# Four graph layers on one core: wave products in full float32, stacked taps, messages and row sums moved to earlier phases, another order

## The chip, the cores and the metric

The kernel runs on one core of a Trainium2 chip. The metric is device time in microseconds (us), the median of three runs. The five compute engines are named as the profile names them: PE is TensorE (PEld its weight loads), DVE is VectorE, ACT is ScalarE, POOL is GpSimd, SP is SyncE, which issues every transfer here. float32 operands are "f32" in the rows, the rounded form that TensorE reads in one pass is "fp32r".

## The reference, cut to what matters

128 graphs with 128 nodes and 128 features pass through four layers, each with a layer norm and a ReLU before it and a residual around it:

```python
h = relu(layernorm(x)); x = x + L0(h, adj)   # conv along the nodes + messages over exp(-dist)*adj, then a GRU
h = relu(layernorm(x)); x = x + L1(h, adj)   # adj @ (x@theta*norm) * norm, mixed with x@W_h by a sigmoid gate, ELU
h = relu(layernorm(x)); x = x + L2(h, adj)   # layernorm, x + relu(adj@h@W_rel + b + h@W_root)
h = relu(layernorm(x)); x = x + L3(h, adj)   # (eps*x + adj@x) @ W1, RMS norm, SiLU, @ W2
# in L0: a 1x1 convolution, batch norm, ReLU, then conv2 with 17 taps over the nodes, 128 -> 128 channels
# in L0: msg = relu(h @ w_msg.T + b_msg);  x_nmp = (exp(-dist) * adj) @ msg
# in L1: norm = (sum of each row of adj + 1e-6) ** -0.5
```

## The kernel before, in words

`graph_layers` holds one stream of instructions for each engine (`@block.tensor`, `@block.scalar`, `@block.vector`, `@block.gpsimd`, `@block.sync`). Nothing schedules at run time: each engine works through its stream in the order in which the code is written, and waits on semaphores (`wait_ge`). Graphs go in 32 groups of four (`PER = 4`, `GROUPS = 32`); a group's tile is 128 partitions by 4 x 128 elements.

A preparation and three phases follow each other. The preparation makes a table of sines and cosines on DVE (`table`), splits all weights into a high fp32r part and a low rest (`weights_hi`, `weights_lo`, `hom_het_hi`, `rel_root_hi` and their `lo`), and makes the Gram matrix of W1 (`make_gram`). PE's phase 1 begins when all of that is done (`PREPARED`, `gram_ready`, `act_setup`).

The 17-tap convolution is done by waves: activations and filters are transformed to 136 waves (`LENGTH`), multiplied wave by wave, and transformed back.

- **Phase 1** (`turn1`): for each group the first norm (`h0n`), a transpose, the 1x1 convolution (`conv1_scaled`), the waves of the activations (`spectrum`, lines 549 and 554) and the waves of four output channels' filters (`filters`, lines 541 and 568), where the 17 taps lie in 17 partitions.
- **Phase 2** (`turn2`): 34 steps of four waves. Each wave's slice of `spectrum` and `filters` is split into high and low parts (`xs_hi`, `ws_hi` on ACT, `xs_lo`, `ws_lo` on DVE, the negated part on ACT and POOL), then PE makes three fp32r products for each f32 product (`wave_products`, lines 498, 500, 502), and the result is stored to DRAM (`d_y`).
- **Phase 3** (`turn3`): all that is left of layer 0, and layers 1 to 3. It is a pipeline of 37 turns written out by hand: in a turn each engine works on up to six groups at once, and `t.back(k)` is the group that is k turns old. The order of these blocks in the code is the order on the engine.

A turn of phase 3 holds, among much else: the messages `h0 @ w_msg` (PE, with the bias on DVE, line 1311, and the ReLU on ACT, line 929), the sums of the adjacency's rows (ACT, line 927), `h1` split into `h1_hi` and `h1_lo` and multiplied with `theta` and `W_h` as three fp32r products each (`two_products`, lines 463 to 465), the same for `h2_col` with `W_rel` and `W_root`, and the norm `h2nn` as four DVE instructions (line 1286). The other products with weights (`split_product`) stay three fp32r products of 512 columns in both kernels.

## Time and profile before

| | |
|---|---|
| median of 3 runs | 1272.57 us (1272.54 to 1275.96) |
| the profiled execution | 1273.05 us, its span 1271.3 us |
| PE busy | 1131.6 us (89%) |
| DVE busy | 1124.3 us (88%) |
| ACT busy | 990.7 us (78%) |
| POOL busy | 663.1 us (52%) |
| mean granted TensorE clock | 0.970 |

The span runs from the first instruction to the last; what lies around it is 1.75 us. The shares are means over phases whose limits differ, so they don't tell which engine bounds a phase. A busy PE in these rows reaches to the modelled end of a matmul, some way past the time at which the next one can start, so the pace of PE is read from start to start.

### The profile page before, as it was taken

The numbers are of one execution on the slowest core, as the hardware profiler recorded it, in microseconds if no ns is written. First come the engines' busy times: TensorE is split into PE (matmuls) and PEld (weight loads), VectorE is DVE, ScalarE is ACT, GpSimd is POOL, SyncE is SP. The second block draws the span as 40 slices with busy tenths as digits, with TensorE's granted clock in tenths as the row PEclk, the third lists the DMA queues.
The fourth block names the chain that finished last, engine by engine and source line by source line (L and its number), as shares of the span: only waits on it lengthen the run. The fifth ranks groups of instructions, "written<-read, shape, count | busy, mean of one in ns | idle before, by whom it ended". The sixth has DMA issues, their size and how long they took to land.

```text
span 1271.3 us, 22776 instructions
## 1 busy us (share of the span) xinstructions
PE 1131.6 (89%) x7512; PEld 991.3 (78%) x7512; DVE 1124.3 (88%) x3102; ACT 990.7 (78%) x2222; POOL 663.1 (52%) x685
## 2 busy tenths in 40 slices
PE   3999955568799999999999999999999999999876
PEld 3888855457688888888888888888888888888765
DVE  5677778835899999999999999999999999999974
ACT  1466699955688888888888887888888888888664
POOL 1233255522466555555666666656555566665542
PEclk9799989979999999999999999999999999999987
DMA  2344423251111111122212111111112221210000
GB/s 98 100 146 148 137 59 92 85 156 50 44 43 51 52 51 52 51 58 74 63 51 60 51 51 51 52 51 52 51 51 62 69 65 52 59 43 26 9 17 17
DMA packets 56596, 81.02 MB, mean 64 GB/s; under 512 B 5120, under 2 KB 22528, under 8 KB 56480
## 3 DMA queue, kind: packets, MB, share of 16 engines
q1 hardware_dynamic: 56480, 79.58, 20.4%
q8 instruction: 60, 0.98, 0.3%
q14 instruction: 56, 0.46, 0.1%
HBM read 53.87 MB, written 25.69 MB: 63 GB/s over the span
## 4 chain that ended last, share of the span: by engine, by line
DVE 43%; PE 19%; ACT 18%; POOL 11%; issue 7%; DMA 1%; SPq 0%; DVEq 0%; POOLq 0%; ACTq 0%
PE bank L446 8%; DVE h2nn L1286 5%; ACT xs_hi L797 4%; POOL masked L1415 4%; ACT h L899 4%; DVE hom L1340 3%; DVE h1n L1273 3%; POOL norm_scale L1430 3%; POOL x_h L1423 2%; PE bank L452 2%; DVE norm_stats L1154 2%; PE bank L568 2%; DVE candidate L1165 2%; PE bank L541 2%; DVE mix L1116 2%
## 5 line engine op out<-in xcount | busy, mean ns | idle before, releaser
L446 PE MATMUL bank<-weights,silu 128*128 128x128 f32 x1024 | 142.5, 285 | 7.1 <-DVE silu L1177 6.3
L446 PEld LDWEIGHTS bank<-weights,silu 128*128 128x128 f32 x1024 | 131.1, 198 | 15.4 <-issue 7.8
L1392 POOL TENSOR_TENSOR perceptron<-perceptron,rms_wide 128x512 f32<-128x512 f32 x32 | 47.2, 1475 | 107.2 <-ACT perceptron L842 107.2
L1286 DVE TENSOR_SCALAR h2nn<-h,norm2b_moments,norm2b_scale 128x128 f32<-128x128 f32 x128 | 97.5, 822 | 0.2 <-POOL norm2b_scale L1437 0.2
L933 ACT ACTIVATE h<-bank 128x512 f32<-128x512 f32 x32 | 19.1, 597 | 99.4 <-PE bank L452 99.4
L1397 POOL TENSOR_SCALAR norm_scale<-norm_moments 128x4 f32<-128x4 f32 x32 | 14.7, 461 | 136.5 <-DVE norm_moments L1172 136.5
L446 PEld LDWEIGHTS bank<-weights,h 128*128 128x128 f32 x512 | 64.6, 197 | 26.3 <-issue 25.1
L446 PE MATMUL bank<-weights,h 128*128 128x128 f32 x512 | 72.0, 285 | 14.5 <-ACT perceptron L886 9.7
L1379 POOL TENSOR_SCALAR ws_lo<-ws_lo 128x256 fp32r<-128x256 f32 x34 | 55.3, 1625 | 53.5 <-DVE ws_lo L1095 53.5
L1452 POOL TENSOR_TENSOR x_b<-x,rows 128x512 f32<-128x512 f32 x32 | 41.5, 1297 | 70.2 <-DVE result L1303 70.2
L498 PE MATMUL bank<-ws_hi,xs_hi 128*128 128x256 f32 x134 | 41.2, 307 | 40.7 <-POOL ws_lo L1379 39.4
L1415 POOL TENSOR_TENSOR masked<-masked,adj 128x512 f32<-128x512 f32 x32 | 55.8, 1744 | 28.7 <-ACT masked L905 28.7
L498 PEld LDWEIGHTS bank<-ws_hi,xs_hi 128*128 128x128 f32 x134 | 26.2, 196 | 46.3 <-DVE xs_lo L1098 46.1
L1370 POOL TENSOR_SCALAR norm_scale<-norm_moments 128x4 f32<-128x4 f32 x32 | 7.3, 228 | 98.4 <-DVE norm_moments L1071 98.4
L1403 POOL TENSOR_TENSOR h_less_n<-h,candidate 128x512 f32<-128x512 f32 x32 | 41.0, 1281 | 30.8 <-ACT candidate L877 30.8
L910 ACT ACTIVATE h<-x,norm_bias,norm_scale 128x128 f32<-128x128 f32 x128 | 52.6, 487 | 4.0 <-DVE norm_bias L1222 4.0
L1095 DVE TENSOR_TENSOR ws_lo<-filters,ws_hi 128x512 fp32r<-128x512 f32 x34 | 39.6, 1165 | 18.0 <-ACT ws_hi L796 18.0
L463 PE MATMUL bank<-h_hi,weights_hi 128*128 128x512 f32 (+1 forms) x128 | 54.5, 425 | 1.2 <-DVE hom L1340 0.7
L1062 DVE TENSOR_SCALAR h0n<-x_first,norm_moments,norm_scale 128x128 f32<-128x128 f32 x128 | 35.7, 341 | 22.3 <-PE bank L452 21.7
L797 ACT ACTIVATE xs_hi<-spectrum 128x512 fp32r<-128x512 f32 x34 | 55.0, 1618 | 0.0
L899 ACT ACTIVATE h<-x,norm_bias,norm_scale 128x128 f32<-128x128 f32 x128 | 52.5, 484 | 1.2 <-DVE norm_bias L1197 1.2
L796 ACT ACTIVATE ws_hi<-filters 128x512 fp32r<-128x512 f32 x34 | 53.1, 1562 | 0.2 <-ACT spectrum L775 0.2
(279 smaller groups left out, 4685.4 us busy)
## 6 DMA issues: line engine op xcount, KB each, us to landing
y_dram<-y_out SPq DMA_DIRECT2D x34, 256.0 KB, 2.3
x_first<-in_x_dram SPq DMA_DIRECT2D x32, 256.0 KB, 2.9
h_dram<-h_first SPq DMA_DIRECT2D x32, 256.0 KB, 4.7
h<-h_dram SPq DMA_DIRECT2D x32, 256.0 KB, 2.7
adj<-in_adj_dram SPq DMA_DIRECT2D x32, 256.0 KB, 2.8
x_in<-in_x_dram SPq DMA_DIRECT2D x32, 256.0 KB, 3.3
adj_rows<-in_adj_rows_dram SPq DMA_DIRECT2D x32, 256.0 KB, 4.0
y_main<-y_dram SPq DMA_DIRECT2D x32, 256.0 KB, 4.2
```

Source lines behind the costliest of these rows:

```text
L446: last = pe.matmul(out[:, b, :], lhs(b), rhs(b), start=start and b == 0, stop=stop, skip_group_check=True)
L463: pe.matmul(out, a_hi, hi, start=start, stop=False, skip_group_check=True)
L498: pe.matmul(tile, x_hi[:, wave, :], w_hi[:, q, blocks, :], start=(q == 0 and wave == cosines), stop=False, skip_group_check=True)
L796: act.activation(ws_hi[g % 3][:, :, 0:2, :], filters[:, :, 4 * g.n:4 * g.n + 4].rearrange("p o (q s) -> p q s o", s=2), ACT.Copy).then_inc ...
L797: act.activation(xs_hi[g % 3][:, :, :], spectrum[:, :, 4 * g.n:4 * g.n + 4].rearrange("p g c -> p c g"), ACT.Copy).then_inc(xs_hi_ready, 1)
L899: last = act.activation(h3[:, b, :], x3[:, b, :], ACT.Relu, bias=norm3_bias[:, b:b + 1], scale=norm3.scale[:, b:b + 1])
L910: last = act.activation(h2[:, b, :], x2[:, b, :], ACT.Relu, bias=norm2_bias[:, b:b + 1], scale=norm2.scale[:, b:b + 1])
L1286: last = dve.tensor_scalar(h2nn[:, b, :], h2[:, b, :], norm2b.moments[:, b, 0:1], norm2b.scale[:, b:b + 1], ALU.subtract, ALU.mult)
L1379: pool.tensor_scalar(ws_lo[g % 3][:, :, 2, :], ws_lo[g % 3][:, :, 0, :].bitcast(F32), -1.0, None, ALU.mult).then_inc(minus_lo_ready, 1)
L1392: pool.tensor_tensor(hidden[3][:, :, :], hidden[3][:, :, :], rms_wide[:, :, :], ALU.mult).then_inc(scaled_3_ready, 1)
L1415: pool.tensor_tensor(masked[:, :, :], masked[:, :, :], adj[g % 4][:, :, :], ALU.mult).then_inc(masked_ready, 1)
L1452: pool.tensor_tensor(x3_b2[:, :, :], x3[:, :, :], row("out"), ALU.add)
```

## The change

Preparation: only the columns and the 1x1 convolution's weights are loaded ahead of phase 1 (`columns_loaded`, `conv1_loaded`). The other weights are loaded by turns 2 and 4 of SP's phase 1 and split in four pieces in the middle of phase 1 (`split_piece`, `low_piece`); the Gram matrix and the inverse waves are made at steps 3 to 7 of phase 2.

Phase 1: the taps of four output channels lie one below another in four blocks of 32 partitions, and `tap_waves` is block-diagonal to match, so one product of 128 partitions and 272 columns takes the place of two of 17 partitions and 136 columns. `filters` is laid out with the wave outside and the channel inside. The messages are made here and stored to DRAM (`d_message`).

Phase 2: no splitting. DVE copies the slice of `spectrum` (`xs`), ACT negates two rows of `filters` and copies the result out, PE multiplies in f32. SP loads a group's adjacency rows at each step and DVE sums them.

Phase 3: no messages and no row sums; `theta`, `W_h`, `W_rel` and `W_root` are used in f32 without a split; `h2nn` is on ACT; the blocks of every engine stand in another order, and much of the work belongs to a group one turn younger.

```diff
-            def two_products(out, hi, lo, weights_hi, weights_lo, first):
+            def two_products(out, tile, two_weights, first):
                 for b in range(2):
-                    last = parts_product(out[:, 2 * b:2 * b + 2, :], hi[:, first + b, :], lo[:, first + b, :],
-                                         weights_hi[:, :], weights_lo[:, :], start=(b == 0), stop=(b == 1))
+                    last = pe.matmul(out[:, 2 * b:2 * b + 2, :], tile[:, first + b, :], two_weights, start=(b == 0), stop=(b == 1),
+                                     skip_group_check=True)
...
+                    pe.matmul(tile, x_waves[:, 2 * q, :], filters[:, cosines:minus_sines + 1:minus_sines - cosines, :], start=(q == 0),
+                              stop=False, skip_group_check=True)
+                    last = pe.matmul(tile, x_waves[:, 2 * q + 1, :], filters[:, sines:cosines + 1, :], start=False, stop=True,
+                                     skip_group_check=True)
...
+                    pe.matmul(four_places(bank[1]), taps[g % 3][:, :], tap_waves[:, 1 * WAVES:2 * WAVES, :], start=True, stop=True).then_inc(filters_done, 1)
...
-                    act.activation(ws_hi[g % 3][:, :, 0:2, :], filters[:, :, 4 * g.n:4 * g.n + 4].rearrange("p o (q s) -> p q s o", s=2), ACT.Copy).then_inc(ws_hi_ready, 1)
+                    act.activation(filters[:, minus_place(g):minus_place(g) + 2, :], filters[:, 4 * g.n:4 * g.n + 4:2, :], ACT.Copy, scale=-1.0).then_inc(minus_ready, 1)
...
+                    dve.tensor_reduce(row_sums[:, PER * g.n:PER * (g.n + 1)], adj_rows[g % 3][:, :, :], mybir.AxisListType.X, ALU.add).then_inc(rows_summed, 1)
...
+                    dve.tensor_copy(xs[g % 3][:, :, :], spectrum[:, :, 4 * g.n:4 * g.n + 4].rearrange("p g c -> p c g")).then_inc(xs_ready, 1)
...
+                        last = act.activation(h2nn[:, b, :], h2[:, b, :], ACT.Identity, bias=norm2b_bias[:, b:b + 1],
+                                              scale=norm2b.scale[:, b:b + 1])
```

On PE, a turn in the middle of phase 1 before (`h0n` is the norm's transpose, `tap_waves` the filters' waves, `waves_in` the activations' waves):

```order
L452 MATMUL bank<-identity,h0n 128x128 x4
L541 MATMUL bank<-tap_waves,taps 128x136 x2
L549 MATMUL bank<-waves_in,c1n 128x136 x2
L554 MATMUL bank<-waves_in,c1n 128x136 x2
L446 MATMUL bank<-conv_scaled,h_first 128x128 x4
L568 MATMUL bank<-tap_waves,taps 128x136 x2
```

The same place in the changed kernel:

```order
L453 MATMUL bank<-identity,h0n 128x128 x4
L552 MATMUL bank<-tap_waves,taps 128x272
L554 MATMUL bank<-tap_waves,taps 128x272
L559 MATMUL bank<-waves_in,c1n 128x136 x2
L564 MATMUL bank<-waves_in,c1n 128x136 x2
L447 MATMUL bank<-weights,h_first 128x128 x4
L447 MATMUL bank<-conv_scaled,h_first 128x128 x4
```

The messages (`weights,h_first`) have come in ahead of the convolution, and the tap products stand together.

On DVE, in the middle of phase 3 before, from `h1n` to the row sums' users (`h_lo` is `h1_lo`, `h_col_lo` is `h2_col_lo`):

```order
L1273 TENSOR_SCALAR h1n<-x,norm_moments,norm_scale 128x128 x4
L1280 SCALAR_TENSOR_TENSOR perceptron<-bank,twice_w_b,perceptron 128x512
L1286 TENSOR_SCALAR h2nn<-h,norm2b_moments,norm2b_scale 128x128 x4
L1292 SCALAR_TENSOR_TENSOR conv_sum<-bank,bn_scale,h_0 128x512
L1297 SCALAR_TENSOR_TENSOR h_lo<-bank,h_hi 128x512
L1303 TENSOR_TENSOR result<-bank,x_b 128x512
L1307 TENSOR_TENSOR gate_tanh<-bank,rows 128x512
L1311 TENSOR_TENSOR message<-bank,rows 128x512
L1316 TENSOR_TENSOR f_hom<-bank,deg_scale 128x256
L1321 TENSOR_SCALAR mean_square<-square_sum,square_bias 128x4
L1325 TENSOR_TENSOR f_hom<-bank,deg_scale 128x256
L1330 TENSOR_TENSOR h_col_lo<-rel,h_col_hi 128x512
```

The same stretch in the changed kernel:

```order
L1323 TENSOR_SCALAR h1n<-x,norm_moments,norm_scale 128x128 x4
L1329 SCALAR_TENSOR_TENSOR perceptron<-bank,twice_w_b,perceptron 128x512
L1335 BN_STATS norm2b_stats<-h 128x6 x4
L1340 BN_AGGR norm2b_moments<-norm2b_stats 128x2 x4
L1345 SCALAR_TENSOR_TENSOR conv_sum<-bank,bn_scale,h_1 128x512
L1348 TENSOR_TENSOR nmp_lo<-bank,nmp_hi 128x512
L1352 TENSOR_SCALAR mean_square<-square_sum,square_bias 128x4
L1357 TENSOR_TENSOR f_hom<-bank,deg_scale 128x256
L1156 TENSOR_TENSOR f_hom<-bank,deg_scale 128x256
L1161 SCALAR_TENSOR_TENSOR norm2b_bias<-norm2b_moments,norm2b_scale 128x4
```

`h2nn`, `h1_lo`, the message and `h2_col_lo` are gone from DVE; `norm2b_bias` has come in.

On PE, in the middle of phase 3, the products of `h1` in the changed kernel, where twelve fp32r products of 256 columns stood (lines 463 to 465 with `hom_het`):

```order
L453 MATMUL bank<-identity,perceptron 128x128 x4
L447 MATMUL bank<-weights,silu 128x128 x4
L476 MATMUL bank<-weights,h 128x256 x4
L447 MATMUL bank<-weights,h 128x128 x4
L447 MATMUL bank<-f_hom,adj 128x128 x4
L458 MATMUL bank<-identity,rms_scale 128x128 x4
```

Four f32 products of 256 columns, gate and `hom` behind them at once; `h2_col` has four more of the same kind later in the turn.

## Rows read from the trace of the kernel before

**Rows 1.** Busy time by stage; PEclk is the granted clock, the last two are DMA.

```profile
core 0: us, PE busy (x) PEld busy (x) DVE busy (x) ACT busy (x) POOL busy (x), PEclk, DMA share, GB/s
24.00:165.00 141.00, 133.06 (x897) 114.43 (x898) 100.17 (x419) 84.12 (x197) 42.05 (x65) 0.92 0.39 122
30.00:47.00 17.00, 16.98 (x64) 14.04 (x65) 8.48 (x38) 5.61 (x13) 4.22 (x7) 0.50 0.29 87
165.00:264.00 99.00, 58.31 (x408) 52.75 (x408) 83.57 (x99) 96.66 (x131) 53.70 (x33) 0.97 0.30 86
264.00:420.00 156.00, 132.08 (x816) 114.85 (x815) 118.40 (x320) 107.10 (x250) 72.59 (x76) 0.92 0.21 64
420.00:1130.00 710.00, 684.29 (x4649) 601.62 (x4649) 694.21 (x1901) 605.04 (x1422) 425.30 (x433) 1.00 0.18 55
1130.00:1271.30 141.30, 116.54 (x718) 100.81 (x716) 114.60 (x312) 94.89 (x219) 66.22 (x68) 0.92 0.08 25
```

**Rows 2.** Timeline of DVE in phase 3: start, us, line, what.

```profile
705.84 3.21 DVE L1286 TENSOR_SCALAR h2nn<-h,norm2b_moments,norm2b_scale 128x128 f32<-128x128 f32 x4
...
735.33 3.22 DVE L1286 TENSOR_SCALAR h2nn<-h,norm2b_moments,norm2b_scale 128x128 f32<-128x128 f32 x4
```

**Rows 3.** Waits of PE from 420 to 1130 us: total, times, longest.

```profile
PE bank L452 <- DVE conv_sum L1292: 12.6, 24, 0.5
PE bank L446 <- ACT perceptron L886: 8.6, 24, 0.5
PE bank L446 <- DVE f_hom L1325: 4.5, 24, 0.2
```

**Rows 4.** Groups of DVE instructions: count, busy us, mean ns, idle before.

```profile
L1286 DVE TENSOR_SCALAR h2nn<-h,norm2b_moments,norm2b_scale 128x128 f32<-128x128 f32 x128 | 97.5, 822 | 0.2 <-POOL norm2b_scale L1437 0.2
L1098 DVE TENSOR_TENSOR xs_lo<-spectrum,xs_hi 128x512 fp32r<-128x512 f32 x34 | 38.0, 1117 | 0.0
L1273 DVE TENSOR_SCALAR h1n<-x,norm_moments,norm_scale 128x128 f32<-128x128 f32 x128 | 35.7, 342 | 7.9 <-POOL norm_scale L1430 5.6
L1297 DVE SCALAR_TENSOR_TENSOR h_lo<-bank,h_hi 128x512 fp32r<-128x512 f32 x32 | 21.6, 676 | 1.7 <-ACT h_hi L934 1.7
```

**Rows 5.** Timeline of PE in phase 3, f32 and fp32r products.

```profile
707.29 1.06 PE L446 MATMUL bank<-masked,message 128*128 128x128 f32 x8
708.18 1.06 PE L446 MATMUL bank<-weights,h 128*128 128x128 f32 x8
...
710.59 0.28 PE L464 MATMUL bank<-hom_het_lo,h_hi 128*128 128x256 f32 x1
710.71 0.28 PE L465 MATMUL bank<-hom_het_hi,h_lo 128*128 128x256 f32 x1
```

**Rows 6.** Groups of ACT instructions, columns as in rows 4.

```profile
L797 ACT ACTIVATE xs_hi<-spectrum 128x512 fp32r<-128x512 f32 x34 | 55.0, 1618 | 0.0
L910 ACT ACTIVATE h<-x,norm_bias,norm_scale 128x128 f32<-128x128 f32 x128 | 52.6, 487 | 4.0 <-DVE norm_bias L1222 4.0
L927 ACT ACTIVATE adj_rows<-adj_rows 128x128 f32<-128x128 f32 x128 | 37.9, 307 | 1.8 <-POOL deg_scale L1419 1.8
```

**Rows 7.** The first inverse products: min/median/max ns, first and last start.

```profile
L446 PE MATMUL bank<-waves,y_main x256: 275/275/421, 277.2 to 1172.5; 128*128 128x128 f32 x128
```

**Rows 8.** Timeline of PE in the middle and at the end of phase 1.

```profile
102.69 0.73 PE L568 MATMUL bank<-tap_waves,taps 17*128 17x136 f32 x4
103.35 0.66 PE L452 MATMUL bank<-identity,h0n 128*128 128x128 f32 x4
...
153.10 0.63 PE L549 MATMUL bank<-waves_in,c1n 128*128 128x136 f32 x4
153.57 0.63 PE L554 MATMUL bank<-waves_in,c1n 128*128 128x136 f32 x4
```

**Rows 9.** The preparation: the wave table's last row, PE's first tap product.

```profile
7.54 0.19 DVE L1006 COPY tap_waves<-tables 128x67 f32<-128x67 f32 x1
...
23.91 0.70 PE L568 MATMUL bank<-tap_waves,taps 17*128 17x136 f32 x4 [0.41 <-DVE conv_scaled L1048]
```

More of the change, by code:

```diff
@@ L418, in turn3 @@
+                g = t.back(7)
                 if g.real:
@@ L562, in turn1 @@
-                g = t.back(0)
-                if g.real:
-                    pe.wait_ge(taps_loaded[g % 3], g.transfers(3))
-                    if g.past(1): pe.wait_ge(filters_0_ready, g.upto(1))
-                    if g.past(6): pe.wait_ge(spectrum_1_ready, g.upto(6))
-                    for b in range(2):
-                        last = pe.matmul(two_graphs(bank[4])[:, b, :], taps[g % 3][:, 0 + b, :], tap_waves[0:TAPS, :], start=(b == 0), stop=True,
-                                         skip_group_check=True)
-                    last.then_inc(filters_0_done, 1)
@@ L951, in _ @@
+                if g.real:
+                    act.wait_ge(hidden_done, g.steps(3, 4))
+                    act.activation(hidden[1][:, :, :], bank[5][:, :, :], ACT.Identity, bias=column("h1")).then_inc(hid_ready, 1)
             turns(turn3, GROUPS, 5)
@@ L1073, in turn1 @@
                 g = t.back(0)
                 if g.real:
-                    dve.wait_ge(x_first_loaded[g % 3], g.transfers(3))
-                    if g.past(1): dve.wait_ge(norm0_moments_steps, g.steps(2, 2, 1))
-                    for b in range(PER):
-                        last = dve.bn_stats(norm0.stats[:, b, :], x_first[g % 3][:, b, :])
-                    last.then_inc(norm0_moments_steps, 1)
-            turns(turn1, GROUPS, 4)
-            dve.wait_ge(spectrum_0_ready, GROUPS)
-            dve.wait_ge(spectrum_1_ready, GROUPS)
@@ L1289, in turn3 @@
-                g = t.back(1)
+                    dve.wait_ge(gram_done, g.upto())
+                    dve.scalar_tensor_tensor(out=square[:, :, :], in0=bank[5][:, :, :], scalar=twice_w1_b1[:, :], in1=agg[:, :, :],
+                                             op0=ALU.add, op1=ALU.mult).then_inc(square_ready, 1)
+                g = t.back(2)
+                if g.real:
+                    dve.wait_ge(h2_ready, g.upto())
+                    for b in range(PER):
+                        last = dve.bn_stats(norm2b.stats[:, b, :], h2[:, b, :])
+                    last.then_inc(norm2b_moments_steps, 1)
+                    dve.wait_ge(norm2b_moments_steps, g.steps(1, 2))
+                    dve.sem_inc(dve_held, 1)
+                    for b in range(PER):
+                        last = dve.bn_aggr(norm2b.moments[:, b, :], norm2b.stats[:, b, :])
+                    last.then_inc(norm2b_moments_steps, 1)
@@ L1491 @@
     arrays, args = {}, []
-    for name, value in (("x", x), ("adj", adj), ("adj_rows", adj_rows), ("weights", weights), ("split", split), ("columns", columns), ("rows", rows), ("taps", taps)):
+    for name, value in (("x", x), ("adj", adj), ("adj_rows", adj_rows), ("weights", weights), ("split", split), ("columns", columns), ("rows", rows), ("taps", taps), ("conv1", conv1)):
         value = np.ascontiguousarray(value)
```

1372 lines of the change are left out of this document (680 added, 692 removed).

## The prediction, made before the changed kernel ran

> **What bounds the kernel now.** I read the busy time by stage first, then the timeline and the waits of the stage that takes most. Phase 3 runs from 264 us to the end, 1007 of the 1271 us, and in its middle, from 420 to 1130 us, two engines are nearly full: DVE 694 of 710 us and PE 684 [rows 1]. The timeline tells them apart. One instruction of DVE, `h2nn`, returns after 735.33 - 705.84 = 29.49 us; that is a turn [rows 2]. PE waits three times in each turn, 12.6 + 8.6 + 4.5 us over 24 turns, 1.07 us a turn, each time for DVE or for ACT work behind DVE [rows 3]. So DVE sets the turn and PE is close behind. The profile counts PE's waits only from a matmul's modelled end: it shows 0.275 us for one [rows 7], while eight f32 ones follow each other in 708.18 - 707.29 = 0.89 us, 0.111 us each [rows 5]. Each of the three waits therefore hides about 0.17 us more. PE's own work in a turn is 29.5 - 1.07 - 0.5 = 27.9 us. ACT has 605/710 of 29.5, 25.1 us, POOL 425/710, 17.7 us [rows 1].
>
> Phase 2 (165 to 264 us) is ACT's: 96.7 of 99 us, 2.91 us for each of the 34 steps [rows 1]. Phase 1 (24 to 165 us) is PE's: 133 of 141 us, and it begins late, PE's first tap product at 23.91 us though the wave table is done at 7.7 [rows 1, 9].
>
> **The change in phase 3.** DVE loses four `h2nn` (4 x 0.82 = 3.3 us) and three whole-tile operations (`h1_lo`, `h2_col_lo`, the message's bias), priced by the first at 0.68 us, 2.0 together [rows 4]. It gains one four-element bias, under 0.7 us. DVE falls from 29.5 to about 24.5 us of work. ACT gains four `h2nn` at 0.49 (1.95) and loses the four row sums at 0.31 (1.2) and three whole tiles (`h1_hi`, `h2_col_hi`, the ReLU of the message), so it ends at or below 25.1 + 0.75 = 25.9 us; I take 23.5 [rows 6]. POOL's work stays.
>
> PE loses the messages, one group of four f32 products, 0.89 us. The 24 fp32r products of 256 columns pace at 710.71 - 710.59 = 0.12 us, 2.9 us a turn. In their place stand eight f32 products of 256 columns. No row shows that shape. By columns one costs twice a product of 128 (0.89/4 = 0.222), 0.445 us, eight 3.56 us; the f32 pair of 136 columns takes 153.57 - 153.10 = 0.47 us, 0.235 each, so the price is proportional there too [rows 5, 8]. The bounds are 0.43 and 0.48. I take 0.445. The sum is -0.9 - 2.9 + 3.6 = -0.2: PE has 27.7 us of work. It is now the fullest engine by 3 us, so PE sets the turn. What is late next are its small waits: `h3` needs the third norm's scale, and in the new order the bias, four ACT instructions (1.9 us) and the aggregation follow each other, and adding the durations along the new order leaves a few tenths to spare; likewise `masked` on POOL ahead of the message product, and `rel` ahead of its own. Behind a waiting PE instruction stands everything else on PE, and who waits for that is the whole turn. I take three waits as now, but shorter, 0.5 us: a turn of 28.2 us. The bounds are 27.7 and the old 29.5.
>
> The whole of phase 3: the first inverse product (`y_main`) of group 0 starts at 277.2 us, 13 us behind the last wave product, and that of group 31 at about 1171.8, so 31 turns take 28.86 us each, 0.6 under the full turn as the first ones are not full; 99.5 us follow [rows 7]. Afterwards `y_main` comes in turn 0, with only the `se` product ahead of it instead of the messages, `se` and the distances: 9 us. Then 31 x (28.2 - 0.5) = 859, then 97: the drain has the same steps less two high/low splits. The stage takes 965 instead of 1007 us. The drain keeps its lower clock, 0.92 in this stretch [rows 1].
>
> **Phase 2.** A step has four f32 products of 256 columns, 1.8 us, and about 0.2 for the start behind a wait. DVE copies a strided tile (1.1 us by `xs_lo`, whose other input is contiguous, against 0.68 for a contiguous pair [rows 4]) and sums rows (0.6 to 0.7, as a tile operation): 1.75. ACT drops the strided 1.6 us reads [rows 6] and keeps a tile of output and half a tile negated, about 1.1. The transfers double to 512 KB a step: at 86 GB/s they take 0.30 of the time, so 287 GB/s is full, and a step can't be under 1.8 us [rows 1]. Four limits lie between 1.1 and 2.0; I take 2.05 us a step, 70 us, and 3 us for the Gram matrix and the inverse waves, which PE now makes here. The bounds are 1.85 and the old 2.91 us. The phase takes 73 instead of 99 us.
>
> **Phase 1 and the preparation.** PE's loop now needs the wave table (7.7 us, 0.8 for four small steps more), four quarter copies on ACT with the load of its table, and the scaled convolution: 12.3 us instead of 23.9, bounds 10 and 15 [rows 9]. Each turn gains the messages, 0.89 us. In the middle, a pair of tap products of 17 partitions takes 103.35 - 102.69 = 0.66 us, at the end a pair of 128 partitions and as many columns 0.47 [rows 8]. So the small shape costs 0.19 us a pair, and its neighbours are slowed too. With 128 partitions and one product of 272 columns (0.47) I take 0.3 us back per pair, 0.6 a turn. A turn goes from 3.9 to 4.2 us, 31 x 0.3 = +9 us. The drain turns, which have no taps, gain the full 0.9 four times, +3.5. The splits of the weights are DVE and ACT work (DVE 100, ACT 84 of 141 us busy), which PE hides; without that cover their 1888 columns, 3.7 tiles at 0.68 us on each of the two engines, are 5 us. The clock stays at half, the 1.2 GHz level, from 30 to 47 us with PE busy throughout [rows 1]; I expect such a stretch again, a little dearer with more work per turn. The wait for the first wave product shortens by 2 us, as no split precedes it. Sum: -11.6 + 9 + 3.5 - 2 + 1 = 0, so phase 2 starts at 165 us as now.
>
> The Trainium skill says otherwise on the taps. "TensorE: Matmul & The Clock Gate", section "LDWEIGHTS (loading the stationary operand)", holds that a load's time goes by columns and not by the rows of the contraction. By that rule, which the 0.66 against 0.47 us speaks against, the 0.6 us would not come back.
>
> **The sum.** 165 + 73 + 965 = 1203 us of span. The profiled execution was 1.75 us over its span (1273.05), which puts it at 1205; it lies 0.5 above the median of 1272.57. I predict 1204 us, 5.4% faster.
>
> **The rivals.**
>
> 1. PE is not freed: the waits of the new order grow to what PE gained, the turn stays at 29.5. For it speaks that PE, ACT and DVE all lie between 23.5 and 28 us and are handed on in a fixed order; against it that DVE has 5 us of slack to catch up. 31 x 1.3 = +40: 1244 us.
> 2. The small shape was not what slowed phase 1, some other switch between products was: a turn of 4.8 us, +0.6 x 31 = +19: 1223 us. The fast pair in rows 8 is from the drain, where there are also fewer waits around it, so it leaves both open. (By the skill's rule above, this is the result.)
> 3. Phase 2 keeps its pace: the strided copy runs at ACT's 1.6 us and meets the doubled transfers, 2.9 us a step: 34 x 0.85 = +29: 1233 us.
> 4. PE has no waits at all in the new order, and its 27.7 us falls by 0.3 as the 8-partition product now stands beside one neighbour instead of two: 27.4 a turn, 31 x 0.8 = -25: 1179 us.
> 5. Slower than before: `h1n` slows down as `h2nn` did. They are the same instruction, yet 0.34 us for one and 0.82 for the other, which ran beside POOL's whole-tile work [rows 4]. In the new order `adj_eps` and `x2_h2` stand on POOL close to `h1n`. It costs 4 x 0.48 = 1.9 us on a path that PE's transpose waits for, and the norm biases, the split of `agg` and `h3` behind them pay it again. It decides from 2.3 us a turn beyond the old 29.5 on, that is 4 us lost to POOL per turn: at 4.5 us, 28.2 + 4.5 = 32.7, 31 x 4.5 = +140: 1344 us. Against it: in the new order POOL is at a four-element power just ahead of `adj_eps`, as it was beside the fast `h1n`. "SBUF — State Buffer" of the Trainium skill, section "Who interferes with whom", calls this an exclusive lock between VectorE and GpSimd: the later instruction waits for the whole earlier one. The trace agrees in kind, 0.82 against 0.34 us.
> 6. The change doesn't do what it says: f32 products of 256 columns cost more than proportionally. At 0.48 us it is +0.3 us a turn and 0.15 a step, +14 us, which lies inside the forecast's range.
>
> **How the numbers follow.** Forecast 0.50, its own range 1188 to 1220; rival 1 0.16, rival 2 0.10, rival 3 0.09, rival 4 0.10, rival 5 0.05. A range from 1174 to 1245 us leaves out rival 5 and the tails. A measurement of this kernel tells 0.3%, 4 us, from no change. Faster is every case but rival 5 and what several add up to: 0.93; within 0.3% 0.02; slower 0.05.
>
> **What would show it.** In the profile after: the turn by the distance of `h1n` to the next, 28.2 us, PE over 95% busy in the middle of phase 3 and DVE near 85%; the f32 products of 256 columns 0.22 us from start to start for each of their two instructions; the last wave product at 238 us, steps of 2.05 us; PE's first tap product near 12 us, phase 1 turns of 4.2 us; `h1n` at 0.34 us. It is wrong if a turn is over 29 us, if a step is over 2.5 us, or if phase 2 starts past 175 us.

## The result and the profile after

The changed kernel takes 1169.93 us (median of 4 runs, 1166.74 to 1178.98) beside 1273.74 us of the kernel before: 0.9195 of its time, 95% interval 0.914 to 0.925. Run again it took 1173.16 us, ratio 0.9199 (0.9169 to 0.9228). The forecast was 1204 us, its range began at 1174: the sign is right, the gain half as large again as forecast (104 instead of 69 us). The traced execution is the slowest of the first four, 1178.98 us with a span of 1177.2, so the comparison by steps below is against the sum's own 1203 us of span. (One of the six executions of the kernel e12 below took 2241 us, with PE at about half its pace from end to end, and stands in no median here.)

Busy time by stage of the changed kernel, with the columns of [rows 1]:

```profile
12.00:30.00 18.00, 14.88 (x52) 11.29 (x53) 7.53 (x38) 5.85 (x15) 3.34 (x5) 0.81 0.56 174
30.00:154.00 124.00, 122.97 (x983) 118.50 (x981) 106.24 (x420) 89.88 (x218) 36.72 (x58) 1.00 0.64 209
154.00:216.00 62.00, 60.96 (x295) 53.61 (x295) 40.96 (x69) 31.02 (x70) 0.00 (x0) 1.00 0.92 275
360.00:1050.00 690.00, 682.47 (x4380) 599.92 (x4379) 629.63 (x1802) 598.81 (x1284) 446.89 (x443) 1.00 0.18 58
1071.50:1177.20 105.70, 81.55 (x462) 70.28 (x461) 71.39 (x196) 63.41 (x147) 44.60 (x46) 0.87 0.04 13
```

PE is full in all three phases now, phase 2 included, where it was busy 58 of 99 us in [rows 1]; DVE has come down from 694 of 710 to 630 of 690 us. The inverse products `y_main` of all groups (first and last start), and the timeline of DVE with one turn in the middle, which answers to [rows 2]:

```profile
L447 PE MATMUL bank<-waves,y_main x256: 271/275/421, 223.3 to 1071.5; 128*128 128x128 f32 x128
```

```profile
605.50 1.11 DVE L1323 TENSOR_SCALAR h1n<-x,norm_moments,norm_scale 128x128 f32<-128x128 f32 x4
633.29 1.10 DVE L1323 TENSOR_SCALAR h1n<-x,norm_moments,norm_scale 128x128 f32<-128x128 f32 x4
```

From the first to the last start in this row, by 31, a return of `y_main` takes 27.36 us. (The last start is that of the last group's eighth product, 0.8 us behind its first, so such quotients are 0.02 us too long; the prediction took the 0.8 us off, and so does the table below.) A full turn, from one `h1n` to the next, is 27.79 us. The kernel before had 28.88 and 29.49. Before, nearly every full turn in the middle lasts 29.47 to 29.50 us; here they scatter from 27.2 to 28.9, and 27.79 is one in the middle of them. Two of PE's waits over the whole run (total, times, longest), and then the timeline of PE in phase 2, where L495 and L497 are the two f32 products of a wave, 256 columns and two instructions each:

```profile
PE bank L447 <- DMA message<-message_dram: 14.1, 17, 2.9
...
PE bank L464 <- POOL h_lo L1419: 7.0, 1, 7.0
```

```profile
154.94 0.60 PE L495 MATMUL bank<-filters,xs 128*128 128x256 f32 x2
155.38 0.59 PE L497 MATMUL bank<-filters,xs 128*128 128x256 f32 x2
155.81 0.59 PE L495 MATMUL bank<-filters,xs 128*128 128x256 f32 x2
156.24 0.59 PE L497 MATMUL bank<-filters,xs 128*128 128x256 f32 x2
```

The three waits of [rows 3] are gone. One that the kernel before didn't have takes their place: the load of a group's messages from DRAM. The products of phase 2 follow each other every 0.43 us without a gap.

| step | forecast | traced | difference |
|---|---|---|---|
| PE's first tap product starts | 12.3 | 12.22 | 0 |
| a turn of phase 1 | 4.2 | 4.06 | |
| first wave product | 165 | 154.4 | -10.6 |
| phase 2, first to last wave product | 73 | 60.2 | -12.8 |
| a step of it | 2.05 | 1.73 | |
| to the first `y_main` | 9 | 8.7 | -0.3 |
| 31 turns | 31 x 27.7 = 859 | 31 x 27.34 = 847.5 | -11.5 |
| from the last group's first `y_main` to the end | 97 | 106.4 | +9.4 |
| span | 1203 | 1177.2 | -25.8 |

So there are three gains that weren't foreseen, of 11 to 13 us each, and one loss of 9. The experiments take them in turn.

### The profile page after: what moved, and what is told of

Read it like the earlier page. It is cut to its first block, busy times and chain, and to the rows that moved or that the text cites. A ratio compares the mean times of both kernels' runs of the same rounds, so it can differ in the third digit from the quotient of the medians.

```text
span 1177.2 us, 21116 instructions
## 1 busy us (share of the span) xinstructions
PE 1111.6 (94%) x6992; PEld 980.3 (83%) x6992; DVE 979.1 (83%) x2910; ACT 906.7 (77%) x1970; POOL 620.1 (53%) x652
## 4 chain that ended last, share of the span: by engine, by line
PE 67%; DMA 9%; ACT 9%; DVE 6%; SPq 3%; POOL 2%; issue 2%; POOLq 0%; DVEq 0%; ACTq 0%
PE bank L447 24%; DMA message<-message_dram 8%; PE bank L476 8%; PE bank L464 6%; PE bank L466 6%; PE bank L465 6%; PE bank L453 5%; PE bank L497 2%; PE bank L495 2%; POOL h_less_n L1436 1%; PE bank L552 1%; PE bank L559 1%; PE bank L564 1%; PE bank L554 1%; PE bank L698 1%
## 5 line engine op out<-in xcount | busy, mean ns | idle before, releaser
L1419 POOL TENSOR_TENSOR h_lo<-h,h_hi 128x512 fp32r<-128x512 f32 x32 | 42.9, 1342 | 75.5 <-ACT h_hi L853 75.5
L476 PE MATMUL bank<-weights,h 128*128 128x256 f32 x256 | 64.9, 399 | 1.8 <-ACT h L885 1.8
L476 PE MATMUL bank<-weights,h_col 128*128 128x256 f32 x256 | 62.3, 387 | 0.5 <-ACT h_col L922 0.5
L908 ACT ACTIVATE h2nn<-h,norm2b_bias,norm2b_scale 128x128 f32<-128x128 f32 x128 | 52.7, 483 | 10.5 <-DVE norm2b_bias L1161 10.5
L476 PEld LDWEIGHTS bank<-weights,h_col 128*128 128x128 f32 x256 | 48.6, 193 | 10.7 <-ACT h_col L922 3.2
L464 PE MATMUL bank<-agg_hi,weights_hi 128*128 128x512 f32 x128 | 53.7, 420 | 0.0
L447 PE MATMUL bank<-masked,message 128*128 128x128 f32 x256 | 39.1, 299 | 14.5 <-DMA message<-message_dram 14.1
L466 PE MATMUL bank<-h_hi,weights_lo 128*128 128x512 f32 (+1 forms) x128 | 50.9, 398 | 0.0
L465 PE MATMUL bank<-h_lo,weights_hi 128*128 128x512 f32 (+1 forms) x128 | 50.9, 397 | 0.0
L466 PE MATMUL bank<-agg_hi,weights_lo 128*128 128x512 f32 x128 | 50.8, 397 | 0.0
```

The lines of the kernel that those rows point to most:

```text
L447: last = pe.matmul(out[:, b, :], lhs(b), rhs(b), start=start and b == 0, stop=stop, skip_group_check=True)
L464: pe.matmul(out, a_hi, hi, start=start, stop=False, skip_group_check=True)
L465: pe.matmul(out, a_hi, lo, start=False, stop=False, skip_group_check=True)
L466: return pe.matmul(out, a_lo, hi, start=False, stop=stop, skip_group_check=True)
L476: last = pe.matmul(out[:, 2 * b:2 * b + 2, :], tile[:, first + b, :], two_weights, start=(b == 0), stop=(b == 1), skip_group_check=True)
L908: last = act.activation(h2nn[:, b, :], h2[:, b, :], ACT.Identity, bias=norm2b_bias[:, b:b + 1], scale=norm2b.scale[:, b:b + 1])
```

## What sets the turn of phase 3

**Which engine set it before.** e8 takes PE's work away, where the prediction held DVE to be the bound.

```diff
                     pe.wait_ge(silu_ready, g.steps(2, 4))
-                    per_graph(bank[3], lambda b: silu[2][:, b, :], lambda b: weight("W2", P, 2 * P), start=False, stop=False)
```

> The kernel before, leaving out one of the four groups of products with W2 in layer 3 (0.89 us of PE in every turn; that part of the output is missing). Theory A, that of the prediction: DVE sets the turn, PE's 0.89 us only lengthen its waits: within 4 us of 1272. Rival B: what ties the turn is PE's order as well as DVE: 10 us or more are gained.

Measured: 1272.75 us, ratio 0.9994 (0.9973 to 1.0015). PE's waits in the middle, from 420 to 1130 us:

```profile
PE bank L452 <- DVE conv_sum L1291: 32.1, 24, 1.3
PE bank L446 <- ACT perceptron L885: 8.7, 24, 0.5
PE bank L446 <- DVE f_hom L1324: 4.5, 24, 0.2
```

The first was 12.6 us in [rows 3]: it grew by 0.81 us a turn, so nearly all of PE's 0.89 us went into the wait for DVE's `conv_sum`, and theory A held. DVE, with what it waits for in its fixed order, set the turn.

**The two parts that relieve DVE, each alone in the kernel before.** e5 moves `h2nn` to ACT; the addition of the result also stands ahead of `h1_lo` on DVE there, so the two are measured together:

```diff
-                    for b in range(PER):
-                        last = dve.tensor_scalar(h2nn[:, b, :], h2[:, b, :], norm2b.moments[:, b, 0:1],
-                                                 norm2b.scale[:, b:b + 1], ALU.subtract, ALU.mult)
+                    dve.scalar_tensor_tensor(out=norm2b_bias[:, :], in0=norm2b.moments[:, :, 0], scalar=-1.0, in1=norm2b.scale[:, :], ...
+                        last = act.activation(h2nn[:, b, :], h2[:, b, :], ACT.Identity, bias=norm2b_bias[:, b:b + 1], scale=...
```

> The kernel before with h2nn on ACT (a four-element bias on DVE, and the result's addition ahead of h1_lo), nothing else. DVE falls from 29.5 to about 26.7 us of work, ACT rises from 25.1 to 27.1, PE stays at 27.9. Theory A (DVE's h2nn was what held the turn): 28.4 us, -31 x 1.1, 1235 to 1242 us. Rival B: the engines hand on in so tight an order that the late h2nn on ACT makes PE wait as long as before: less than 10 us gained.

Measured: 1239.07 us, ratio 0.9754 (0.9709 to 0.98), as theory A had it. PE waits 0.3 us in all from 420 to 1100 us, and `y_main` returns after 27.83 us (28.88 before):

```profile
L448 PE MATMUL bank<-waves,y_main x256: 275/275/421, 276.6 to 1139.4; 128*128 128x128 f32 x128
```

e4 uses f32 products without a split in the kernel before:

```diff
-                    last = parts_product(out[:, 2 * b:2 * b + 2, :], hi[:, first + b, :], lo[:, first + b, :],
-                                         weights_hi[:, :], weights_lo[:, :], start=(b == 0), stop=(b == 1))
+                    last = pe.matmul(out[:, 2 * b:2 * b + 2, :], tile[:, first + b, :], two_weights, start=(b == 0), stop=(b == 1),
+                                     skip_group_check=True)
```

> The kernel before with one part of the change alone: h1 and h2_col are used in f32 (eight f32 products of 256 columns in place of 24 fp32r ones), and their high and low tiles are gone, two whole-tile operations from DVE and two from ACT; the order stays. In the changed kernel such a product took 0.4325 us, so PE gains 3.46 - 2.88 = 0.6 us a turn and has 28.5; DVE falls from 29.5 by 1.4 to 28.1. Theory A (the slower of PE and DVE plus a few tenths of waits sets the turn): 28.8 us instead of 29.5, 31 x 0.7 = -20 us, near 1252. Rival B: PE, now the fullest, keeps its waits of 1.6 us, a turn of 29.5 or more: 0 to +20 us.

Measured: 1263.96 us, ratio 0.9935 (0.9915 to 0.9955), 9 us gained: halfway between the theories. From 420 to 1100 us the wait for `conv_sum` is still 12.0 us in 23 turns, and `y_main` returns after 28.65 us. Two operations less for DVE bring little; that this is because the one it is late with, `conv_sum`, stays behind `h2nn` is argued from this wait. So moving `h2nn` gives 34 of the 104 us by itself.

**The way back.** e2 puts `h2nn` on DVE again in the changed kernel (the edit of e5 reversed, and PE's transpose of it waits for `f_het` as well).

> The changed kernel with h2nn back on DVE (four instructions and no bias, as before) and gone from ACT. Theory A: DVE is busy 629.6 of 690 us in the middle of phase 3, 25.2 us of a turn of 27.6; four h2nn at 0.82 us less a small bias bring it to 28 us, over PE's 27.3, and the new order has no room for it: a turn of 28.3 us or more, +30 us or more, 1200 us. Rival B: the other three whole-tile operations that left DVE are enough; h2nn at 0.35 us, if nothing of POOL stands beside it, gives 26.5 us of DVE work, PE still sets the turn, and the total is within 8 us of the changed kernel.

Measured: 1195.51 us, ratio 0.939 (0.9353 to 0.9427), beside the changed kernel's 0.9199 on the same chip: 22 us slower, between the theories. By `y_main` a turn is 28.08 us, against 27.21 in the changed kernel's second trace, e0. Four `h2nn` are cheaper here than in [rows 4]:

```profile
L1156 DVE TENSOR_SCALAR h2nn<-h,norm2b_moments,norm2b_scale 128x128 f32<-128x128 f32 x92 | 41.0, 504 | 0.0
```

DVE is busy 614.3 of 670 us there, so not full. PE waits 20 times for `h_col` on ACT, 3.3 us, which e0 doesn't have, and 8.7 us for the message, against 6.4 in e0. That the others come late because they stand behind `h2nn` in DVE's order is argued from these waits. The prediction took a full engine for the criterion; here moving one operation costs 22 us though DVE is busy 92% and PE 98%.

**The wait that was not foreseen.** SP issues the load of the messages (line 393) at the start of the turn that uses them. Ahead of that, at the end of its turn before, stand the load of `y_main` (line 422), which waits until PE has done the inverse products of two groups earlier, and the store of a result. e1 puts the load ahead of that of `y_main`, a turn earlier:

```diff
-                g = t.back(3)
...
+                g = t.back(2)
                     sp.dma_start(message[g % 3][:, :, :], d_message[:, g.n, :, :]).then_inc(message_loaded[g % 3], 16)
```

> The changed kernel once more, unaltered, on the same chip as the next three, as their base. Its four times so far lie between 1166.7 and 1179.0 us, median 1169.9. Theory: that spread is TensorE's clock in the ends of the phases; the median comes out at 1170 again, within 4 us, and in the trace a step of phase 2 is 1.73 us and y_main returns after 27.3 to 27.4 us. Rival: the 1177.2 us of the traced execution is typical and the others were lucky: a median of 1175 or more.

> The changed kernel with one load moved: a group's messages are fetched in the turn before the one in which they are used, ahead of the load of y_main, instead of at the start of the turn of use. Theory A: SP stands in a wait for PE's inverse products just behind that place, so the load starts late and lands only when PE wants it; PE waits 14.1 us for it over 17 times in the traced execution of the changed kernel, and that goes: 8 to 14 us faster than the unaltered one, near 1160 us, no wait of PE for the message in the middle of phase 3. Rival B: the same queue then delays y_main by as much, or PE waits for the next thing instead (ACT is 87% busy there): within 4 us of the unaltered one.

Measured: e0 1173.16 us (1167.7 to 1174.4), as expected but for a slightly shorter return of `y_main`, 27.21 us; e1 1149.28 us (1146.0 to 1155.1), ratio 0.9023 (0.8989 to 0.9056): 24 us, 2.0%, off the changed kernel. e1 once more, as the base of another run:

> The kernel with the messages fetched a turn earlier once more, unaltered, as the base of the next one on the same chip. Its six times so far have the median 1149.3. Theory: 1149 again, within 4 us.

Measured: 1151.75 us, ratio 0.9032 (0.8996 to 0.9068). In e1's trace PE doesn't wait for a message between 360 and 1030 us. Its busy time there, the `y_main` row, and DVE's timeline with two `h1n`:

```profile
360.00:1030.00 670.00, 669.20 (x4345) 596.92 (x4344) 594.46 (x1795) 590.63 (x1273) 452.43 (x440) 1.00 0.19 61
```

```profile
L447 PE MATMUL bank<-waves,y_main x256: 271/275/417, 222.4 to 1050.0; 128*128 128x128 f32 x128
```

```profile
621.37 1.10 DVE L1323 TENSOR_SCALAR h1n<-x,norm_moments,norm_scale 128x128 f32<-128x128 f32 x4
648.60 1.12 DVE L1323 TENSOR_SCALAR h1n<-x,norm_moments,norm_scale 128x128 f32<-128x128 f32 x4
```

27.23 instead of 27.79 us a turn. `y_main` returns after 26.70 us, in e0 after 27.21: 15.8 us in 31 turns. Theory A had named the cause, with 8 to 14 us for it. The rows of waits had promised less (14.1 us over the whole of e0, 5.0 in e1), since a wait is counted only from a matmul's modelled end, as the prediction had read it from [rows 3]. Another 5 us of the two traces lie behind the last `y_main` (105.8 us in e0, 100.9 in e1), where the granted clock is 0.87 in e0 and 0.90 in e1; so the sure part of the 24 us is 16.

**Is PE alone the bound then?** PE is busy 669 of 670 us. e7 and e9 take the same 0.89 us of PE's work away, as e8 did, in e1 and in the changed kernel:

```diff
                     pe.wait_ge(silu_ready, g.steps(3, 4))
-                    per_graph(bank[6], lambda b: silu[1][:, b, :], lambda b: weight("W2", P, 1 * P), start=False, stop=False)
```

> The kernel with the messages fetched a turn earlier (1149 us), leaving out one of the four groups of products with W2 in layer 3 (four f32 products, 0.89 us of PE in every turn; that part of the output is missing). Theory A: PE alone sets the turn, it is busy 669.2 of 670 us there: 31 x 0.89 = -27 us, 1122. Rival B: ACT (590 of 670) or the chain between the engines is next within half a microsecond: less than 15 us gained, and PE waits by the difference.

> The changed kernel, messages fetched late as it is, leaving out one of the four groups of products with W2 (0.89 us of PE per turn; that part of the output is missing). With the messages early the same cut moved the turn from 26.70 to 26.46 us and PE then waited for h1n: a next limit lies 0.3 us under PE's 27.2. Theory A: the changed kernel's turn of 27.2 to 27.4 is PE's 26.7 plus waits for the message, whose issue follows PE's inverse products by SP, so that the landing is tied to PE's turn: less work in between only lengthens the wait: under 6 us gained. Rival B: PE's work alone sets it: -20 us or more.

Measured: e7 1149.66 us, ratio 0.9028 (0.9009 to 0.9047), not to be told from e1's 1149.28 and e11's 1151.75; e9 1151.73 us, ratio 0.9043 (0.8991 to 0.9095), 21 us off the changed kernel. Theory A fell in both. In e9 rival B's number came, 20 us or more, but not by its reason, PE's work alone, as the turns show. In e7 PE waits for DVE's `h1n` in every turn. The wait, and then two `h1n` of e7 in DVE's timeline:

```profile
PE bank L453 <- DVE h1n L1322: 9.2, 25, 0.7
```

```profile
644.40 1.11 DVE L1322 TENSOR_SCALAR h1n<-x,norm_moments,norm_scale 128x128 f32<-128x128 f32 x4
671.45 1.11 DVE L1322 TENSOR_SCALAR h1n<-x,norm_moments,norm_scale 128x128 f32<-128x128 f32 x4
```

The same timeline of e9:

```profile
647.05 1.11 DVE L1322 TENSOR_SCALAR h1n<-x,norm_moments,norm_scale 128x128 f32<-128x128 f32 x4
674.10 1.11 DVE L1322 TENSOR_SCALAR h1n<-x,norm_moments,norm_scale 128x128 f32<-128x128 f32 x4
```

Both turn in 27.05 us. e7 does so in nearly every turn, as e1 does in 27.24; e9 does in most, and in the others the message still comes late. So there is a floor of 27.05 under PE's 27.23. What PE waits for there is `h1n`; which link of the order in which DVE, ACT and POOL hand on towards it binds is open. In the changed kernel, at 27.79, fetching early gives 0.56 us a turn, less work 0.74, and both together no more than that. In e9 `y_main` returns after 26.68 us, 16 us less than e0 in 31 turns; the rest of its 21 lies in the last stretch and the clock there. In e7 it returns after 26.46, 7 us less than in e1's trace, of the 28 that the removed work would be worth. A PE row of 100% therefore didn't mean that less PE work is as much time gained.

## Phase 2: what bounds a step

e3 loads the adjacency rows of one graph a step instead of four; DVE sums these four times, so that its work stays. The load's edit:

```diff
-                    sp.dma_start(adj_rows[g % 3][:, :, :], d_adj_rows[:, min(g.n, GROUPS - 1), :, :]).then_inc(rows_loaded[g % 3], 16)
+                    sp.dma_start(adj_rows[g % 3][:, 0:1, :], d_adj_rows[:, min(g.n, GROUPS - 1), 0:1, :]).then_inc(rows_loaded[g % 3], 16)
```

> The changed kernel, but in phase 2 each step loads the adjacency rows of one graph instead of four and sums these four times, so three of four row sums are left out; the transfers of a step fall from about 526 to 330 KB. Theory A: PE's four f32 products of 256 columns, 4 x 0.4325 us, bound the step at 1.73 us: it stays, and the total is within 3 us of the changed kernel. Rival B: the transfers at 304 GB/s (1.73 us as well) bound it, and PE's pace of 0.4325 is stretched by them: a step of 1.5 to 1.65 us, 3 to 7 us off.

Measured: 1173.96 us, ratio 0.9209 (0.9173 to 0.9244), the same as e0's 1173.16. The stretch from 157 to 214 us, first of e0, then of e3:

```profile
157.00:214.00 57.00, 56.87 (x272) 49.60 (x270) 37.57 (x65) 28.47 (x67) 0.00 (x0) 1.00 0.97 290
```

```profile
157.00:214.00 57.00, 56.77 (x272) 49.82 (x270) 38.35 (x66) 28.78 (x67) 0.00 (x0) 1.00 0.69 184
```

The DMA share falls from 0.97 to 0.69, PE makes the same 272 matmuls. PE bounds the step at 4 x 0.4325 = 1.73 us, and the transfers fit underneath with 3% to spare. The prediction also overpriced DVE's copy out of `spectrum`, in the same strided order as before; here it is beside the operations that answer to [rows 4 and 6], all of the changed kernel:

```profile
L1141 DVE COPY xs<-spectrum 128x512 f32<-128x512 f32 x34 | 21.0, 624 | 8.5 <-PE bank L497 6.0 <-ACT spectrum L777 2.4
L818 ACT ACTIVATE y_out<-bank 128x512 f32<-128x512 f32 x34 | 20.3, 598 | 30.8 <-PE bank L497 29.8 <-DMA y_dram<-y_out 0.9
```

0.62 us for DVE's strided copy, where DVE's strided subtraction had taken 1.12 and ACT's strided read 1.62 [rows 4, 6].

## Phase 1: the small shape and the slow stretch

e6 contracts over 128 partitions in the kernel before, the further 111 of `taps` filled with zeros once (the other tap product is edited alike):

```diff
-                        last = pe.matmul(two_graphs(bank[2])[:, b, :], taps[g % 3][:, 2 + b, :], tap_waves[0:TAPS, :], start=(b == 0), stop=True,
+                        last = pe.matmul(two_graphs(bank[2])[:, b, :], taps[g % 3][:, 2 + b, :], tap_waves[:, :], start=(b == 0), stop=True,
```

> The kernel before, whose tap products in phase 1 contract over 128 partitions instead of 17 (111 of them zeros), the columns and the number of products unchanged. Theory A, that of the prediction: the small shape slows these products and their neighbours, 0.66 against 0.47 us a pair; two pairs a turn give 0.4 us and the neighbours up to 0.2: turns of 3.91 us become 3.3 to 3.5, 13 to 19 us less in all. Rival B (it is the switch between different products that costs, and by the Trainium skill, TensorE: Matmul & The Clock Gate, section LDWEIGHTS, a load does not depend on the rows): turns stay at 3.9 and the total within 3 us.

Measured: 1258.35 us, ratio 0.9885 (0.9861 to 0.9908), 14 us. PE's timeline of e6 in one turn, beside [rows 8] of before:

```profile
103.67 0.73 PE L569 MATMUL bank<-tap_waves,taps 128*128 128x136 f32 x4 [0.53 <-DMA taps<-in_taps_dram]
104.24 0.60 PE L453 MATMUL bank<-identity,h0n 128*128 128x128 f32 x4
104.68 0.63 PE L542 MATMUL bank<-tap_waves,taps 128*128 128x136 f32 x4
105.14 0.63 PE L550 MATMUL bank<-waves_in,c1n 128*128 128x136 f32 x4
105.61 0.63 PE L555 MATMUL bank<-waves_in,c1n 128*128 128x136 f32 x4
106.07 1.05 PE L447 MATMUL bank<-conv_scaled,h_first 128*128 128x128 f32 x8
106.98 0.73 PE L569 MATMUL bank<-tap_waves,taps 128*128 128x136 f32 x4
```

106.98 - 103.67 = 3.31 us a turn, against 3.91 before: though 111 of the 128 rows are zeros, the turn is 0.6 us shorter. A tap pair takes 0.57 instead of 0.66 us in the same place, and the transposes behind it 0.44 instead of 0.58, so the neighbours pay as well, as was forecast.

It is not the small shape by itself that costs. Ahead of these turns two tap pairs follow each other, first in the kernel before, then in e6:

```profile
25.25 0.70 PE L568 MATMUL bank<-tap_waves,taps 17*128 17x136 f32 x4 [0.64 <-ACT filters L783]
25.79 0.62 PE L541 MATMUL bank<-tap_waves,taps 17*128 17x136 f32 x4
```

```profile
25.88 0.70 PE L569 MATMUL bank<-tap_waves,taps 128*128 128x136 f32 x4
26.42 0.63 PE L542 MATMUL bank<-tap_waves,taps 128*128 128x136 f32 x4
```

From the first pair to the second it is 0.54 us in both. In the middle of the phase, too, the products of a 17-row group follow each other after 0.12 us, as in e6. The 0.6 us lie where the number of rows changes from one product to the next, four times a turn in the kernel before and never in e6, about 0.15 us at each change. Around the 8-partition product of phase 3 it looks the same: groups of eight products take 0.99 and 1.08 us there, against 0.89 elsewhere.

The Trainium skill, "TensorE: Matmul & The Clock Gate", section "LDWEIGHTS (loading the stationary operand)", has the load's time go by columns alone. The trace agrees on the load: first the kernel before, then e6, medians of 185 and 190 ns.

```profile
L568 PEld LDWEIGHTS bank<-tap_waves,taps x128: 181/185/333, 23.9 to 146.1; 17*128 17x128 f32 x128
```

```profile
L569 PEld LDWEIGHTS bank<-tap_waves,taps x128: 186/190/203, 23.2 to 133.5; 128*128 128x128 f32 x128
```

What the prediction and e6's rival B drew from it, that the 0.6 us would not come back, doesn't follow: the time is lost between products and not in the load.

Every second turn e6 waits for a load of taps, so from the seventh group's tap product to the last one's its mean turn is 3.73 us and not 3.31, against 3.91: 5 us in 25 turns. The larger part lies further ahead: from the first group's tap product to the seventh's it is 16.7 us, and 24.0 before. From 27 to 48 us, but for a wait, PE worked slowly in the kernel before, at the lower of its two levels, 0.50 granted from 30 to 47 [rows 1]; in e6 the products take about twice their time only from 29.9 to 33.4 us. e10 has the small shape in the first eight groups alone:

```diff
+                        ... taps[g % 3][0:TAPS if g.n < 8 else P, 2 + b, :], tap_waves[0:TAPS if g.n < 8 else P, :], ...
```

> The kernel before with tap products over 128 partitions from group 8 on and over 17 in the first eight. In the one with 128 throughout the stretch at half clock that is 17 us long before (30 to 47 us) is under 3 us. Theory A (the clock falls where PE works with the small shape early on): the stretch is back, 12 us or more at 0.5, and the total is 7 to 9 us above that kernel's 1258. Rival B (the shape has nothing to do with the clock, it was the start's timing): under 6 us at 0.5, within 4 us of 1258.

Measured: 1266.87 us, ratio 0.995 (0.9923 to 0.9977), 8.5 us above e6. The slow stretch is back: but for a wait, all products take twice their time from PE's first tap product, at 22.9 us, to 48.5. A part of it in PE's timeline:

```profile
35.81 1.27 PE L569 MATMUL bank<-tap_waves,taps 17*128 17x136 f32 x4
37.02 1.11 PE L453 MATMUL bank<-identity,h0n 128*128 128x128 f32 x4
38.06 1.27 PE L542 MATMUL bank<-tap_waves,taps 17*128 17x136 f32 x4
39.26 2.08 PE L447 MATMUL bank<-conv_scaled,h_first 128*128 128x128 f32 x8
```

The busy time of that stretch, whose granted clock is the third number from the right:

```profile
36.00:42.00 6.00, 6.00 (x23) 4.94 (x24) 3.61 (x14) 1.91 (x4) 1.26 (x2) 1.00 0.28 87
```

Theory A by the time, and by the durations; by the letter of the clock row (1.00) it would have been B. Every matmul has twice its duration, and 23 of them stand in 6 us, as 24 do in the same 6 us of the kernel before with 0.50 granted, so here the row of the clock is wrong and the durations are right. From the first group's tap product to the seventh's it is 25.6 us, 8.9 more than in e6, which is the whole difference. Under 2 of these, an estimate from 0.6 us in each of the three turns that hold transposes, are the price of the changing row count. What the changed kernel still loses early on is a wait: the load of the fifth group's taps is issued behind the weights. e12 and e13 give e1 a fourth buffer, and the waits and counts that go with it:

```diff
-                taps = early_ring(one, "taps", 3, [P, P])
+                taps = early_ring(one, "taps", 4, [P, P])
```

> The same with four buffers for the taps in phase 1 instead of three. Before that, the load of the fifth group's taps is issued at 16.38 us, behind the weights, because the fourth group's had to wait 10 us for PE's first products; PE waits 3.8 us for it, and its clock is at half behind the wait. Theory A: the loads are issued early, the wait goes and with it the half-clock work behind it: 3 to 6 us less, 1144 to 1146. Rival B: the waits move on (to h0n, or the weights' arrival for the messages), since the data has to come in anyhow: within 2 us of the base.

> The kernel with the messages early and four buffers for the taps once more, for its trace: the first wave product is to start 3 to 6 us earlier than the 153.7 us of its base, with no wait of PE for the taps at 22 us. If the wait has gone and the first wave product is not earlier, the gain of 5 us in the times (1146 against 1152) comes from elsewhere.

Measured: e12 1146.19 us (five executions), ratio 0.899 (0.8953 to 0.9026), beside e11's 0.9032; e13 1146.48 us, ratio 0.9004 (0.897 to 0.9037). PE's timeline at the same place and the row of the wave products (first and last start), first of e11, then of e13:

```profile
22.51 1.15 PE L552 MATMUL bank<-tap_waves,taps 128*128 128x272 f32 x2 [3.55 <-DMA taps<-in_taps_dram]
23.45 1.11 PE L554 MATMUL bank<-tap_waves,taps 128*128 128x272 f32 x2
```

```profile
L495 PE MATMUL bank<-filters,xs x134: 379/379/382, 153.7 to 212.9; 128*128 128x256 f32 x134
```

```profile
18.63 0.62 PE L552 MATMUL bank<-tap_waves,taps 128*128 128x272 f32 x2
19.09 0.62 PE L554 MATMUL bank<-tap_waves,taps 128*128 128x272 f32 x2
```

```profile
L495 PE MATMUL bank<-filters,xs x134: 379/379/382, 148.2 to 207.4; 128*128 128x256 f32 x134
```

The wait of 3.55 us cost 5.5: behind it PE ran at half pace for over three microseconds, as the 1.15 and 1.11 us of the two products show that take 0.62 at full pace. The first wave product comes at 148.2 instead of 153.7 us. The times' intervals of e11 and the four-buffer kernel overlap, so that the whole is faster rests on two runs of it that agree (1146.2, 1146.5 against 1149.3, 1151.8) and on this row. It is the fastest version here, 10% under the kernel before.

## Why the prediction was right and wrong

The direction was right, and so was the engine that sets the turn before. What failed are terms of the sum: the step of phase 2 (2.05 us forecast, 1.73 measured), the opening of phase 1, and PE's work in a turn of phase 3 (27.7 forecast, 27.23 measured), each priced too dear, and the drain, priced too cheap. In the turn the waits that were named are not those that came.

- **Right:** DVE sets the turn before (e8), PE is hidden under it; the preparation (12.3 against 12.22 us); the tap products on 128 partitions give back 0.6 us a turn with their neighbours, so rival 2 falls (e6); `h1n` stayed at 0.34 us, so rival 5 falls; `y_main` 9 us behind the last wave product (8.7). Rivals 1, 3 and 6 fall by the turn of 27.79 us, the step of 1.73 and the product of 0.4325.
- **Right by number, wrong by reason, the tap products** ("the small shape costs 0.19 us a pair"): the 17-row products cost no more among themselves. The changes of row count around them cost about 0.15 us each.
- **Wrong, phase 2** ("I take 2.05 us a step", "3 us for the Gram matrix"): four limits of 1.1 to 2.0 us were raised to a value above all of them. The 0.2 us for a start behind a wait, in PE's limit, doesn't exist: the products follow each other without a gap, which is put down to the three buffers of `xs`, argued and not tested. DVE's copy was priced by a subtraction that takes nearly twice as long. 34 x 1.73 = 58.8 of the 60.2 us leave 1.4 for the setup. A gain of 12.8 us. Even the chosen lower bound of 1.85 was too high.
- **Wrong, phase 1** ("I expect such a stretch again, a little dearer"): from the first group's tap product to the seventh's it is 19.6 us, where 24.0 stood before and the prediction's terms make it about 27. That is 7 of the 10.6 us. The stretch of 17 us at half pace shrank to two pieces, 12 to 18 and 22.6 to 28 us. e10 against e6 shows that in the kernel before the tap products of 17 rows, which the prediction had seen only as a price per pair, brought it on; for the changed kernel this is argued from there. The other 3.5 us are 25 turns of 4.06 instead of 4.2.
- **Wrong, the turn** ("PE has 27.7 us of work", "three waits as now, but shorter, 0.5 us"): PE's work is 27.23 us, as in e1. The eight products take 1.73 and 1.54 us in two groups, 3.27 and not 3.56, the 24 they replace 3.0 and not 2.9. None of the three named waits came. The message load, 0.56 us a turn with what its waits hide, stood in their place, so that the half microsecond of waits came out by luck: the full turn of 27.79 lies 0.4 under the forecast's 28.2. The prediction followed no load through SP's queue. That PE sets the new turn holds in e1 by 0.2 us only, over the floor of 27.05.
- **Wrong, the end** ("the drain has the same steps less two high/low splits", 97 us): 106.4 us. What was ahead of `y_main` in a turn was taken off the front, 13 to 9 us, and not added behind the last one, though the turn holds it all the same; that accounts for 4 us by the prediction's own numbers. The clock doesn't account for the rest: behind the last `y_main` it is 0.88 before and 0.87 here, while PE is busy 75.9 us there before and 81.6 here. The other 5 us stay open. The clock does move this stretch from one execution to the next: e3, with the same instructions, took 101.4 us behind its last `y_main` at 0.93, against 105.7 here.
- Of the rivals the fourth comes nearest by its number, a full turn of 27.4 us without waits. Not by its reason: around the 8-partition product PE's steps are 0.99, 1.08 and 0.91 us before and 0.99, 1.08 and 0.99 after, so nothing was saved there; PE's work is 27.23, under its 27.4, and the message's wait came on top. The range was too narrow on the fast side because the forecast placed each unknown term near its slow end, and three such terms went the same way.

## What to carry to other kernels

A load that is issued in the turn of its use, behind another load that waits for the same engine, is late in each turn by design: follow every new transfer through its queue. Where the tile's price is bounded by several engines, take the largest bound for the step and add nothing without a row that shows it. When PE shows as full, take some of its work away before believing it: 0.89 us of 27.2 were worth 21 us beside the messages' wait, and without it 7 us by the traces and none that the times can tell.

## What the runs showed of the hardware that was not expected

- A change in the number of rows from one f32 product to the next costs about 0.15 us; the turn with four such changes takes 3.91 us, without them, the rows filled up with zeros, 3.31 (e6). 17-row products next to each other are as fast as those of 128 rows, and their loads take 185 against 190 ns. Early in the run the 17-row products go with PE at half pace for 17 us and more, which is 3.5 us without them (e6, e10). Why is open.
- The recorded clock can miss slow work: 1.00 in e10 where every matmul took twice as long, 1.00 from 12 to 18 us of the changed kernel, where tap products take 1.11 us instead of 0.62, and 1.00 in the execution of 2241 us.
- A short wait of PE near the start costs more than itself: 3.6 us of wait, 5.5 us of time (e13).
- DVE copies a strided tile of 512 in 0.62 us, no slower than its two-input operation on contiguous ones (0.68, [rows 4]), but subtracts from the same stride in 1.12; ACT needs 1.62 to read it.
- f32 products of 256 columns run at 0.4325 us each back to back, slightly under twice the 0.222 of 128 columns.
